# Fused two-layer block: row maxima sent between two weight loads, and output work placed in other steps of the attention loop

**Trace summary.** How to read it: one execution, slowest core, us unless ns; L and a number is a source line. 1 busy time by engine, 2 the same in 40 slices (tenths; PEclk the granted TensorE clock), 3 DMA queues, 4 the chain that set the end, 5 groups by cost and what they waited for, 6 DMA issues and landing times.

```text
span 792.8 us, 13938 instructions
## 1 busy us (share of the span) xinstructions
PE 666.1 (84%) x5392; PEld 536.3 (68%) x5392; DVE 443.4 (56%) x1443; ACT 312.7 (39%) x607; POOL 186.7 (24%) x224
## 2 busy tenths in 40 slices
PE   2777599999999757878879787878666899999998
PEld 1223489999999535656656565656444688888887
DVE  7999745555554354583737373746443455545453
ACT  2121154444444324553535353525333244444442
POOL 7565320000000311312121222212100222222222
PEclk9999699999999867997979797979787799999999
DMA  5444100000000011120111111111110000000000
GB/s 172 117 131 138 53 1 1 1 2 1 1 1 1 14 20 32 35 62 13 41 32 39 35 39 35 40 34 33 37 54 2 0 8 7 7 8 7 7 1 14
DMA packets 20641, 25.36 MB, mean 32 GB/s; under 512 B 2528, under 2 KB 16224, under 8 KB 20320
## 3 DMA queue, kind: packets, MB, share of 16 engines
q1 hardware_dynamic: 20576, 24.47, 11.0%
HBM read 19.75 MB, written 1.05 MB: 26 GB/s over the span
## 4 chain that ended last, share of the span: by engine, by line
PE 65%; DVE 24%; DMA 5%; ACT 2%; issue 2%; POOL 1%; SPq 0%; DVEq 0%; ACTq 0%
PE ps L83 15%; PE ps L84 14%; PE ps L85 14%; PE ps L1081 6%; PE ps L1062 4%; DVE ps L1342 4%; PE ps L651 4%; DMA q_blocks<-max_t 4%; PE ps L1065 3%; PE ps L1042 3%; PE ps L1025 3%; DVE xn_then_rope L1365 3%; DVE w_lo L227 3%; DVE row_max L1339 3%; DVE mixed_t L377 2%; DVE z L369 2%
## 5 line engine op out<-in xcount | busy, mean ns | idle before, releaser
L83 PE MATMUL ps<-w_hi,xt_hi 128*128 128x352 f32 (+4 forms) x368 | 133.0, 361 | 3.1 <-DVE xt_lo L484 1.9
L84 PE MATMUL ps<-w_lo,xt_hi 128*128 128x352 f32 (+4 forms) x368 | 127.2, 346 | 0.0
L85 PE MATMUL ps<-w_hi,xt_lo 128*128 128x352 f32 (+4 forms) x368 | 127.1, 345 | 0.0
L1339 DVE TENSOR_REDUCE row_max<-ps 128x2 f32<-128x256 f32 x128 | 53.9, 421 | 123.5 <-PE ps L1042 123.5
L610 ACT ACTIVATE silu_gate<-ps 128x176 f32<-128x176 f32 (+1 forms) x168 | 56.5, 338 | 140.6 <-PE ps L85 140.3
L1263 ACT ACTIVATE probs<-ps 128x1024 f32<-128x1024 f32 x64 | 65.5, 1023 | 69.8 <-PE ps L1065 69.2
L83 PE MATMUL ps<-w_hi,hidden_t_hi 128*128 128x256 f32 (+1 forms) x272 | 81.9, 301 | 0.0
L83 PEld LDWEIGHTS ps<-w_hi,xt_hi 128*128 128x128 f32 x368 | 71.0, 193 | 10.9 <-DVE xt_lo L484 2.7
L84 PE MATMUL ps<-w_lo,hidden_t_hi 128*128 128x256 f32 (+1 forms) x272 | 76.2, 280 | 0.0
L85 PE MATMUL ps<-w_hi,hidden_t_lo 128*128 128x256 f32 (+1 forms) x272 | 76.2, 280 | 0.0
L85 PEld LDWEIGHTS ps<-w_hi,xt_lo 128*128 128x128 f32 x368 | 70.9, 193 | 6.0
(11 more groups left out here) (170 smaller groups left out, 1391.4 us busy)
## 6 DMA issues: line engine op xcount, KB each, us to landing
w_raw<-in_w_ffn SPq DMA_DIRECT2D x32, 404.0 KB, 3.4
q_blocks<-q_t SPq DMA_DIRECT2D x64, 48.0 KB
toeplitz<-in_toep SPq DMA_DIRECT2D x16, 128.0 KB, 2.0
residual<-in_x SPq DMA_DIRECT2D x2, 512.0 KB, 4.4
ctx_t<-in_ctx_t SPq DMA_DIRECT2D x1, 1024.0 KB, 7.0
wa_raw<-in_w_attn SPq DMA_DIRECT2D x1, 1024.0 KB, 4.8
out<-residual SPq DMA_DIRECT2D x8, 128.0 KB, 1.7
mask_q<-in_mask_q SPq DMA_DIRECT2D x8, 64.0 KB, 1.9
```

Of the source, the lines that this page charges most:

```text
L83: pe.matmul(out, hi, w_hi, start=first, stop=False)
L84: pe.matmul(out, hi, w_lo, start=False, stop=False)
L85: return pe.matmul(out, lo, w_hi, start=False, stop=last)
L1339: dve.tensor_reduce(MX[:, part, 1, at:at + 2, r], bank.rearrange("p (j w s) -> p j w s", j=2, w=2)[:, :, 1, :], AX_X, ALU.max)
```

**Old kernel.**

- median of 3 runs: 795.0 us (793.7 to 795.32)
- the profiled execution: 794.54 us, span 792.8 us
- busy share of the span: PE 84%, PEld 68%, DVE 56%, ACT 39%, POOL 24%
- the stretch 412 to 475 us, in the attention: of 63 us: PE 50.90, DVE 37.26, ACT 30.79, POOL 15.32 busy; granted clock 0.86
- the stretch 349 to 412 us: of 63 us: PE 49.34, DVE 33.63, ACT 24.91, POOL 13.51 busy; granted clock 0.81
- chain that ended last, whole span: PE 65%, DVE 24%, DMA 5%

**Task.**

```python
q = q * cos + _rotate_half(q) * sin
k = k * cos + _rotate_half(k) * sin
scores = jnp.einsum('bhqd,bhkd->bhqk', q, k) * inv_sqrt_d
scores = scores + attention_mask
w = jax.nn.softmax(scores.astype(jnp.float32), axis=-1).astype(q.dtype)
attn_output = jnp.einsum('bhqk,bhkd->bhqd', w, v)
...
a_scores = jnp.einsum('bhqd,bhkd->bhqk', q, a_k) * inv_sqrt_d
a_scores = jnp.tanh(gate) * jax.nn.softmax(a_scores.astype(jnp.float32), axis=-1).astype(q.dtype)
attn_output = attn_output + jnp.einsum('bhqk,bhkd->bhqd', a_scores, a_v)
...
x = x + jnp.tanh(g_xattn[1]) * L1_xattn(layernorm(x), mask, ctx_2048, ...)
```

**Modification.** SyncE sends the second half's maxima between the two weight loads of a pass, and the masks after them. The turned normalised input of the sequence two ahead takes its PSUM bank before the output projection, which moves from step 3 to step 4 on TensorE. ScalarE's copy of the divided output moves from step 2 to 3. On VectorE the output's products move from step 1 to 2, the remainder of the split from 2 to 3, the residual from 3 to 4, and the adapter keys from 6 to 5.

```diff
                     if b > 0:
-                        order += [(cls.FM1, b), (cls.FO0, b - 1), (cls.FO1, b - 1)]
+                        order += [(cls.FM1, b)]
                     if b + 2 < NSEQ:
-                        order += [(f, b + 2) for f in front[:4]]
+                        order += [(cls.FX, b + 2)]
+                    if b > 0:
+                        order += [(cls.FO0, b - 1), (cls.FO1, b - 1)]
+                    if b + 2 < NSEQ:
+                        order += [(f, b + 2) for f in front[1:4]]
...
+                def weights(b, slot):
+                    sp.wait_ge(later_lo, 1 + 2 * b + slot)
+                    sp.dma_start(w_raw[:, self.next_weights(b, slot)], w_ffn1[2 * b + slot]).then_inc(in_raw[slot], 16)
+
                 def body(b, par, front, blocks):
+                    weights(b, 0)
+                    if b > 0:
+                        self.maxima_blocks_sync(sp, b, 1)
                     if front:
                         sp.wait_ge(self.sqread, 2 + 16 * (b + 1))
                         sp.wait_ge(self.mask_lo, b + 1)
                         self.masks_sync(sp, b + 2, par)
-                    for slot in range(2):
-                        sp.wait_ge(later_lo, 1 + 2 * b + slot)
-                        sp.dma_start(w_raw[:, self.next_weights(b, slot)], w_ffn1[2 * b + slot]
-                                     ).then_inc(in_raw[slot], 16)
-                    if b > 0:
-                        self.maxima_blocks_sync(sp, b, 1)
+                    weights(b, 1)
...
-                        if g == 3 and out:
-                            self.project_out_tensor(pe, b - 1)
                         if g == 3 and front:
                             self.turn_x_tensor(pe, b + 2)
+                        if g == 4 and out:
+                            self.project_out_tensor(pe, b - 1)
...
-                        if g == 2 and out:
+                        if g == 3 and out:
                             self.turned_out_scalar(act, b - 1)
...
-                        if m == 0 and out:
-                            self.out_vector(dve, b - 1, 0)
-                        if m == 1 and out:
-                            self.out_vector(dve, b - 1, 1)
-                            self.out_vector(dve, b - 1, 2)
-                        if m == 2 and out:
-                            self.out_rest_vector(dve, b - 1)
+                        if m < 3 and out:
+                            self.out_vector(dve, b - 1, m)
...
                         if m == 3 and out:
-                            self.residual_vector(dve, b - 1)
+                            self.out_rest_vector(dve, b - 1)
                         if m == 3 and front:
                             self.x_vector(dve, b + 2)
+                        if m == 4 and out:
+                            self.residual_vector(dve, b - 1)
                         if m == 4 and front:
                             self.rope_vector(dve, b + 2)
-                        if m == 6 and front:
+                        if m == 5 and front:
                             self.adapter_keys_vector(dve, b + 2)
```

**Estimate beforehand.** TensorE was taken to set the attention pass's pace except where it waits, longest before step 4. About 6.6 us in seven passes (46) plus 12 us for keys gave 58 us, about 737; forecast 740 us, range 724 to 762.

**Effect.** Change in run time: -7.8%.

The changed kernel takes 732.4 us (median of 4, 731.2 to 733.48) against 794.35 us before: ratio 0.9223, 95% interval 0.9198 to 0.9248, or 62 us less. The forecast was 740 us, with 724 to 762 as the range. The profiled execution has a span of 729.4 us. From its page: busy time, the granted clock in 40 slices, the chain by engine.

A forecast was written before the change was run, and what follows sets the result against it.

The forecast's parts named there:

- early maxima, alone: Attention, before step 4: maxima sent at about 428.4 us land before needed, removing 3.3 us wait plus estimated 2.5 us clock.
- adapter keys a step earlier, added: Turns of step 6: removes most of their 2.2 us wait, low clock included; about 2 us in each of six passes.
- output work in later steps, added: Projection and residual leave step 3 for step 4: estimated 1.5 us less waiting, about 0.7 taken back, in seven passes.
- about 3 taken off: Allowance for VectorE, full through steps 0 to 3: forecast set at 740 us where the sum gave about 737.
- the low clock was put down to the transfer: Step 4 after the transfer's wait: estimated 2.5 us a pass if clock stays up, 0.86 us in probability matmuls.
- VectorE was feared to stall in order in steps 3 to 5: Strongest slower case: VectorE stalls on ScalarE's copies, projections wait, clock stays low; about 805 us, slower chance 0.03.

**Why the prediction was right in its time, and where its terms were off.**

**The main cause: the second half's maxima no longer wait behind a weight load.** Before, SyncE sent them only after the second weight load of the pass, which waited until ScalarE and GpSimd had split the piece before it; the data had been ready for 8 us. TensorE stood 3.0 to 3.3 us for the transfer in the first five passes and 4.8 and 6.0 us in the last two, 26.3 us over the seven passes of the attention's loop that have an output to write. With SyncE's new order alone the kernel took 759.2 us, 34 us of the 62, and TensorE's idle time in those passes fell by 26.2 us. With everything else changed and SyncE's old order kept it took 796.6 us, no faster than before. So the new order is not only the largest part, it is the condition of the others: until the transfer goes early, whatever TensorE saves ahead of it becomes a longer wait (6.7 us instead of 3.3).

**The terms of the sum, each against its run.**

| what | forecast, us | measured, us | idle in seven passes | busy in seven passes |
|---|---|---|---|---|
| early maxima, alone | 5.8 x 7 = 40.6 | 34 | -26.2 | -7.7 |
| adapter keys a step earlier, added | 2 x 6 = 12 | 21 | -11.9 | -5.2 |
| output work in later steps, added | 0.8 x 7 = 5.6 | 7 | +1.2 | -7.1 |
| sum | 58 (740 us after about 3 taken off) | 62 | -36.9 | -20.0 |

The measured columns come from three kernels, each with one part more, by their ratios to the kernel before (0.9572, 0.9312, 0.9223 of 794.35 us). The keys are worth about as much, 20 us, when the output work is already moved (752.4 against 732.4 us), and the output work 7 us also without the keys (759.2 against 752.4 us): once the maxima go early, the parts add. That the sum came out only 4 us off is in part luck: 7 us too much for the early maxima stand against 9 us too little for the keys.

**The step that failed: the low clock was put down to the transfer.** The prediction gave 2.5 us of each pass to the low clock behind the transfer's wait, if the clock stayed up without that wait. But in the kernel before the clock fell ahead of it. In the pass from 423.6 us TensorE stood for the transfer from 437.5 to 440.8 us; two stretches ahead of that wait (us, busy times, granted clock, DMA share, GB/s):

```profile
433.80:435.90 2.10, 1.99 (x16) 1.71 (x16) 2.10 (x11) 0.43 (x1) 1.59 (x1) 1.00 0.00 0
435.90:437.50 1.60, 0.67 (x2) 0.29 (x2) 1.06 (x6) 0.00 (x0) 0.31 (x1) 0.51 0.26 30
```

So it was in the first five of the seven passes: the clock fell 12.2 to 12.7 us into the pass, behind a 1.7 us wait for the row maxima that had ended at 10.2 us, and the wait for the transfer began only at 13.9 us. With the early maxima alone the clock fell at the same place, 12.2 to 12.9 us into six of the passes, and in the pass from 411.2 us step 4 still took 1.87 us for its 32 probability matmuls, against 1.01 us at the full clock. In passes two to five TensorE was busy for only 0.3 to 0.5 us less. The rest came from the first pass, 3.4 us, where the clock now also stayed up at the turns of step 6, and from the last two, 2.9 us, where the clock had fallen during the transfer's wait. So 7.7 us came from the clock instead of 17.5, 10 us too little, while the wait itself gave 26 us instead of 23.

**The step that was right in size for another reason: moving the output work.** The prediction counted 1.5 us less waiting a pass, because the next sequence's transposes would no longer wait for the residual and ScalarE's exponential no longer for the output's division, less 0.7 us of new waits. With this part added TensorE's idle time did not fall at all (15.0 to 16.2 us over seven passes). Step 4 begins 3.4 us earlier in the pass (10.5 instead of 13.9 us after its start), but the projection and the waits for its input and its residual, which stood ahead of it, now come behind it. What it brought is the clock: the waits of 1.7 and 0.7 us ahead of step 4 became 1.2 us ahead of it and 0.6 and 0.7 us around the projection, and in the passes compared step 4's 32 probability matmuls take 1.01 us instead of 1.87. The change of clock is measured, 7.1 us less busy for the same matmuls. Which of the waits brings it is not shown, as no run moved a wait by itself. Two waits close together are not needed: in the sixth of the seven passes of the kernel without this part the 1.7 us wait stands alone, and the clock fell there too, 12.5 us into the pass.

The Trainium skill says under "TensorE: Matmul & The Clock Gate", "A second HAM failure mode: psum-queue depth-cycling", that in a kernel measured there short idle times between groups of matmuls made TensorE's clock swing between its two levels. The trace of the kernel before agrees: at 435.9 us the clock fell with no wait longer than 1.7 us yet in that pass. How much TensorE idles in all does not tell the clock: with 15.0 and 16.2 us of idle time in seven passes, the same matmuls were busy for 197.3 us in one kernel and 190.2 us in the other.

**The adapter keys were worth nearly twice the forecast.** The 2.2 us wait of the turns was seen, and the low clock behind it was seen in the eight transposes at 1.94 us, but the sum took only 2 us a pass for both. With the keys put back in step 6 the kernel took 752.4 us, 20 us more, of which its profile shows 18.6 us in the attention. With the keys moved while the output work stands in its old steps, in the seven passes 11.9 us of the gain is waiting and 5.2 us the clock, and the pass ahead of them, which has this wait too, gives 3.8 us. The turns now start when GpSimd has finished the query stack, 0.3 us after TensorE asks.

**What did not happen:** VectorE was feared to stall in order in steps 3 to 5 and to hold the projections back. It does hold them, by 0.6 and 0.7 us a pass, and it sets the pace of the first half of a pass now: in the chain of the pass from 399.4 to 430.8 us VectorE has the stretch from 399.9 to 415.3 us, and its share of the whole chain has grown from 24 to 27%.

**What to carry to other kernels.**

A transfer that a fast engine needs should not stand, in an issuing engine's order, behind one whose wait hangs on a slow chain; look for the wait of the issue ahead of it, not for the transfer's own time. Free the latest arrival of a step first: speed gained ahead of a fixed arrival only lengthens the wait. When TensorE's busy time falls and its idle time does not, the gain is the clock; so count both for each part. Before the low clock behind a wait is counted as a gain of removing it, look whether the clock fell during that wait or already ahead of it.

**What the runs showed that was not expected.**

**VectorE held until GpSimd had finished.** In the changed kernel a small VectorE operation on 32 columns, which takes 0.18 us elsewhere, takes 1.25 us in the pass from 399.4 us and ends at 412.50 us, as GpSimd's w_lo, the remainder of a weight split, ends at 412.46. In the sixth of the seven passes (timeline, 505.5 to 508.8 us):

```profile
506.14 1.89 POOL L227 TENSOR_TENSOR w_lo<-w_raw,w_hi 128x808 fp32r<-128x808 f32 x1 [9.89 <-ACT w_hi L222]
...
506.52 1.54 DVE L1359 TENSOR_SCALAR max_split<-row_max 128x32 fp32r<-128x32 f32 x1
...
508.68 0.48 PE L83 MATMUL ps<-wa_hi,ctx_then_out_t_hi 128*128 128x128 f32 x1 [1.54 <-DVE ctx_then_out_t_lo L1386]
```

It ends with GpSimd's operation again, at 508.06 against 508.03 us, and TensorE's projection waits 1.5 us behind it. VectorE's operation runs 16 times in the kernel. Nine times it doesn't meet w_lo, and it takes 0.18 us. Seven times it starts while w_lo runs, and each time it ends 0.03 to 0.04 us after w_lo, having taken 0.62 us once, 1.25 us five times and 1.54 us once. In the kernel before the two meet as well, but six of seven times only for w_lo's last 0.1 us, and there it takes 0.18 us. The new placement has moved the two operations onto each other, and the projection's 0.6 us wait in the first five passes comes behind it too. The Trainium skill, "GPSIMD Engine Reference", "Specifications", says that GpSimd shares its SBUF interfaces with VectorE, in contention with VectorE operations in a two-port mode or with two SBUF inputs. The common ends agree; in which mode this operation ran, the trace does not show.

**The same wait, with and without the low clock.** That sixth pass has the same instructions in the kernel with the adapter keys put back, and the same 1.5 us wait. Its stretch in both (us, busy times, granted clock, DMA share, GB/s), first with the keys put back, then in the changed kernel:

```profile
519.70:544.70 25.00, 22.89 (x343) 16.40 (x343) 20.70 (x93) 12.50 (x18) 4.79 (x6) 1.00 0.19 50
```

```profile
495.00:523.10 28.10, 26.03 (x342) 18.88 (x342) 20.89 (x93) 12.59 (x18) 4.80 (x6) 0.88 0.18 46
```

One stays at the full clock, the other falls and is 3.1 us longer. One pass of one trace thus doesn't tell what a wait costs in clock; the seven passes together tell more.
